# Attention products as column halves of TensorE, with the evacuation of a block moved to VectorE alone

## The edit

The two heads of a PV step become two matmuls with 64 columns each, into the lower and upper half of the partitions of one PSUM bank; two more matmuls with 64 columns of ones give the row sums of both heads in a second bank, in the same halves. The projection jobs and FFN products inside attention are split into the same column halves (those before attention, and the FFN of the last sequence, stay as they were). In a cell the second half of a projection job moves ahead of PV. DVE evacuates a closed block with one copy and one transpose over all 128 partitions; ACT makes no copies in attention. Waits on the row sums replace those on the second head's PV. V lies without gaps in SBUF.

```diff
-    vsb = sb("vsb", [128, NT * VW], BF16)
+    vsb = sb("vsb", [128, NT * D], BF16)
+    ones16 = sb("ones16", [128, DK], BF16)
...
+        def qkmm_heads(m, lo, hi, b):
+            k, P = m % TPP, m // TPP
+            qb, w = k // 2, k % 2
+            for c in range(lo, hi):
+                for h in range(2):
+                    o = (w * DC + c) * 128 + 64 * h
+                    ins = e.matmul(bank(b)[64 * h:64 * h + 64, :], wqk[P % 2][:, o:o + 64],
+                                   uT[:, c * S + qb * 512:c * S + qb * 512 + 512],
+                                   start=(c == 0), stop=(c == DC - 1), skip_group_check=True)
...
-            e.matmul(bank(4 + x % 3)[:, sg:512],
-                     vsb[:, j * VW + p * 192 + 64 * h:j * VW + p * 192 + 64 * h + 128],
-                     PT[I % NPT][:, 512 * h + sg:512 * h + 512],
-                     start=(j == 0), stop=last(i),
-                     skip_group_check=True).then_inc(s_done, 1)
+            for h in range(2):
+                ins = e.matmul(bank(4 + x % 3)[64 * h:64 * h + 64, sg:512],
+                               vsb[:, j * D + (2 * p + h) * DK:j * D + (2 * p + h + 1) * DK],
+                               PT[I % NPT][:, 512 * h + sg:512 * h + 512],
+                               start=(j == 0), stop=last(i), skip_group_check=True)
+            ins.then_inc(s_pv, 1)
+
+        def rowsum(s, i):
...
+            x = 2 * group(s, i) + 1
+            if j == 0 and x >= 3:
+                e.wait_ge(s_pvev, x - 2)
+            for h in range(2):
+                ins = e.matmul(bank(4 + x % 3)[64 * h:64 * h + 64, sg:512], ones16[:, :],
+                               PT[I % NPT][:, 512 * h + sg:512 * h + 512],
+                               start=(j == 0), stop=last(i), skip_group_check=True)
+            ins.then_inc(s_sum, 1)
...
+                k = job_at(u, 1)
+                if k is not None:
+                    qkmm_heads(s * NTIL + k, DC // 2, DC, 7)
                 if u >= 2:
-                    pv(s, 2 * u - 4, 0, s_pva)
-                    pv(s, 2 * u - 3, 0, s_pva)
-                    pv(s, 2 * u - 4, 1, s_pvb)
-                    pv(s, 2 * u - 3, 1, s_pvb)
+                    pv(s, 2 * u - 4)
+                    pv(s, 2 * u - 3)
+                    rowsum(s, 2 * u - 4)
+                    rowsum(s, 2 * u - 3)
...
-                    qkmm(m, 0, DC // 2, 7)
-                k = job_at(u, 1)
-                if k is not None:
-                    qkmm(s * NTIL + k, DC // 2, DC, 7)
+                    qkmm_heads(m, 0, DC // 2, 7)
...
-                    ymm(q, x, 7)
+                    ymm_halves(q, x, 7)
...
-            e.copy(nrm[G % 2][r, :], bank(4 + x % 3)[r, :]).then_inc(s_pvc, 1)
...
-            e.transpose(rb[G % 2][l, :], bank(4 + x % 3)[l, :]).then_inc(s_pvev, 1)
+            e.tensor_copy(nrm[G % 2][:, :], bank(4 + x % 3)).then_inc(s_pvev, 1)
+            e.wait_ge(s_sum, I + 1)
+            e.transpose(rb[G % 2][:, :], bank(4 + (x + 1) % 3)).then_inc(s_pvev, 1)
...
-            e.reciprocal(rcp[0:64, :].unsqueeze(2), col[64:128])
-            e.reciprocal(rcp[64:128, :].unsqueeze(2), col[0:64]).then_inc(s_rc, 1)
+            e.reciprocal(rcp[:, :].unsqueeze(2), col).then_inc(s_rc, 1)
```

More of the change, by code:

```diff
@@ L24 @@
 NPAIR = NH // 2
-VW = 192 * NPAIR
 PERM64 = []
@@ L189, in build_program @@
     s_qk, s_qkev, s_rmul, s_rope = (sem(n) for n in ("qk_mm", "qk_ev", "rope_mul", "rope"))
-    s_s, s_exp, s_msk, s_pva, s_pvb, s_pvev, s_pvc, s_rc, s_rb, s_norm = (
-        sem(n) for n in ("s_mm", "exp", "mask", "pv_mmA", "pv_mmB", "pv_ev", "pv_copy", "l_rcp", "l_rb", "norm"))
+    s_s, s_exp, s_msk, s_pv, s_sum, s_pvev, s_rc, s_rb, s_norm = (
+        sem(n) for n in ("s_mm", "exp", "mask", "pv_mm", "sum_mm", "pv_ev", "l_rcp", "l_rb", "norm"))
     s_womm, s_x1, s_bn2, s_st2, s_ln2, s_rs2, s_t, s_zb, s_acc, s_ztr, s_zT = (
@@ L287, in qkmm @@
         def qkmm(m, lo, hi, b):
-            p, k = (m % NTIL) // TPP, m % TPP
-            P = m // TPP
+            k, P = m % TPP, m // TPP
             qb, w = k // 2, k % 2
@@ L295, in qkmm @@
                                start=(c == 0), stop=(c == DC - 1))
+            if hi == DC:
+                ins.then_inc(s_qk, 1)
+        def qkmm_heads(m, lo, hi, b):
+            k, P = m % TPP, m // TPP
+            qb, w = k // 2, k % 2
[5 more added lines that the diff above has]
+                                   start=(c == 0), stop=(c == DC - 1), skip_group_check=True)
             if hi == DC:
@@ L313, in scores, with pv @@
             ins.then_inc(s_s, 1)
-        def pv(s, i, h, s_done):
+        def pv(s, i):
             p, qb, j = STEPS[i]
@@ L318, in pv @@
             sg = max(0, j - 4 * qb) * 128
[L319 to L323, removed]
+            x = 2 * group(s, i)
+            e.wait_ge(s_exp, I + 1)
+            if diag(i):
+                e.wait_ge(s_msk, s * NDIAG + DIAG_AT[i] + 1)
             if j == 0 and x >= 3:
                 e.wait_ge(s_pvev, x - 2)
-                e.wait_ge(s_pvc, x - 2)
-            e.matmul(bank(4 + x % 3)[:, sg:512],
-                     vsb[:, j * VW + p * 192 + 64 * h:j * VW + p * 192 + 64 * h + 128],
-                     PT[I % NPT][:, 512 * h + sg:512 * h + 512],
-                     start=(j == 0), stop=last(i),
-                     skip_group_check=True).then_inc(s_done, 1)
+            for h in range(2):
[5 more added lines that the diff above has]
+        def rowsum(s, i):
+            p, qb, j = STEPS[i]
+            I = s * NS + i
+            sg = max(0, j - 4 * qb) * 128
+            x = 2 * group(s, i) + 1
[6 more added lines that the diff above has]
+            ins.then_inc(s_sum, 1)
         def womm(s, t):
@@ L355, in ztr @@
                 e.wait_ge(s_pvev, 2 * (n // NT + 1) * NG)
-                e.wait_ge(s_pvc, 2 * (n // NT + 1) * NG)
             transposes(bank16(4 + n % 2), zb[n % 2]).then_inc(s_ztr, 1)
@@ L408, in ymm, with ymm_halves @@
                      start=True, stop=True).then_inc(s_y, 1)
+        def ymm_halves(q, x, b):
+            t, nb = x // 2, x % 2
+            if x == 0:
+                e.wait_ge(s_hev, (q + 1) * NQB)
+                e.wait_ge(s_sel, 2 * (q + 1))
+            for h in range(2):
+                o = t * 128 + 64 * h
+                ins = e.matmul(bank(b)[64 * h:64 * h + 64, :], hT[0:97, o:o + 64],
+                               wupsel[0:97, nb * 512:(nb + 1) * 512],
+                               start=True, stop=True, skip_group_check=True)
+            ins.then_inc(s_y, 1)
         e.wait_ge(s_id, 16)
@@ L502, in vev @@
             e.wait_ge(s_vmm, n + 1)
[L503 to L506, removed]
+            e.copy(vsb[:, t * D:(t + 1) * D], bank(2 * (n % 2), 2)).then_inc(s_vev, 1)
         def softmax(s, i):
@@ L513, in softmax @@
             if I >= NPT:
-                e.wait_ge(s_pvb, I - NPT + 1)
+                e.wait_ge(s_sum, I - NPT + 1)
             src = bank(2 * (I % 2), 2).rearrange("p (h f) -> p h f", h=2)[:, :, sg:512]
@@ L589, in scalar_program @@
                 e.wait_ge(s_sel, 2 * s)
[L590 to L598, removed]
+            for i in range(NS):
+                softmax(s, i)
             for t in range(NT):
@@ L651, in qkev, with pvev @@
                          ropeA[:, qb * 512:qb * 512 + 512]).then_inc(s_qkev, 1)
-        def pvev(s, i, h, s_done):
+        def pvev(s, i):
             I, G = s * NS + i, group(s, i)
-            x = 2 * G + h
-            e.wait_ge(s_done, I + 1)
-            if h == 0 and G >= 2:
+            x = 2 * G
+            e.wait_ge(s_pv, I + 1)
+            if G >= 2:
                 e.wait_ge(s_norm, G - 1)
-            if h == 0 and s > 0 and i == 3:
+            if s > 0 and i == 3:
                 e.wait_ge(s_sel, 2 * s)
-            l = slice(64 - 64 * h, 128 - 64 * h)
-            e.transpose(rb[G % 2][l, :], bank(4 + x % 3)[l, :]).then_inc(s_pvev, 1)
+            e.tensor_copy(nrm[G % 2][:, :], bank(4 + x % 3)).then_inc(s_pvev, 1)
+            e.wait_ge(s_sum, I + 1)
+            e.transpose(rb[G % 2][:, :], bank(4 + (x + 1) % 3)).then_inc(s_pvev, 1)
         def sums(G):
@@ L699, in norm2 @@
                 e.wait_ge(s_norm, (s + 1) * NG)
-                e.wait_ge(s_pvb, (s + 1) * NS)
+                e.wait_ge(s_sum, (s + 1) * NS)
             e.tensor_scalar(t32[n % 2][:, :], x_tile(s, t)[:, :], mv2[n % 2][:, 0:1],
@@ L773, in vector_program @@
         e.memset(epsc[:, 1:2], EPS * EPS).then_inc(s_cst, 1)
-        e.memset(vsb[:, :].rearrange("p (t b c) -> p t b c", b=3, c=64)[:, :, 1:2, :],
-                 1.0).then_inc(s_cst, 1)
+        e.memset(ones16[:, :], 1.0).then_inc(s_cst, 1)
         stats1(0)
@@ L828, in vector_program @@
                 if closes(u - 2):
-                    pvev(s, 2 * u - 3, 0, s_pva)
-                    pvev(s, 2 * u - 3, 1, s_pvb)
+                    pvev(s, 2 * u - 3)
             for t in range(NT):
@@ L896, in normalise @@
             e.wait_ge(s_rb, G + 1)
```

(1 more changed line is left out.)

## The computation

```python
u = layernorm(x)
q, k, v = split(einsum("bsd,ed->bse", u, W_qkv))       # 16 heads of 64
scores = einsum("bhqd,bhkd->bhqk", rope(q), rope(k)) / 8
attn = softmax(where(causal, scores, -inf), axis=-1)
x = x + einsum("bsd,ed->bse", einsum("bhqk,bhkd->bhqd", attn, v), W_o)
z = layernorm(layernorm(x))                            # with gains and biases
idx = argmax(softmax(batchnorm(mean(z, 1)) @ Wr + br)) # one expert per sequence
gate = softmax(...)[idx]
h = relu(z @ W_down[idx] + b_down[idx])
out = x + gate * (h @ W_up[idx] + b_up[idx])
```

## Where the time went without the edit

| | before |
|---|---|
| time, median of 3 runs | 2317.06 us (2315.09 to 2342.2) |
| profiled execution: time / span of its slowest core | 2316.56 us / 2315.0 us |
| granted TensorE clock, mean of the slowest core | 0.969 |
| PE busy | 2015.4 us (87%), 10696 matmuls |
| weight loads (PEld) busy | 823.6 us (36%), 10696 loads |
| ACT busy | 1474.5 us (64%), of it exps 1084.9 us and copies of PV outputs 147.6 us |
| DVE busy | 1198.7 us (52%), of it transposes of row sums 182.8 us |
| POOL busy | 1206.7 us (52%) |
| PV matmuls (L327) | 2560, mean 353 ns |
| projection matmuls for q and k (L292) | 2048, mean 381 ns |

### Profiler output for the unedited kernel

The page is one execution under the profiler, slowest core; times in us unless marked ns, Lnnn a source line. Parts: engine busy times, 40 slices in busy tenths (PEclk is TensorE's granted clock), DMA queues, the critical chain, the costliest instruction groups (busy, mean ns, idle before and its releaser), DMA issues.

```text
span 2315.0 us, 39786 instructions; the slowest of 8 cores (2304.9 to 2315.0 us)
## 1 busy us (share of the span) xinstructions
PE 2015.4 (87%) x10696; PEld 823.6 (36%) x10696; DVE 1198.7 (52%) x2256; ACT 1474.5 (64%) x2011; POOL 1206.7 (52%) x1300
## 2 busy tenths in 40 slices
PE   3989989888989999989898999998988899999895
PEld 1423333334433333334442333332444233333342
DVE  4534444449544445546844445543874454444484
ACT  1268878865337777786434777778542677777760
POOL 0166766635056666653406666664422666666361
PEclk9999999999999999999999999999999999999995
DMA  8101000176402112139521112216841122111704
GB/s 184 55 10 19 10 10 10 45 183 201 128 14 61 47 46 57 54 97 268 165 82 28 46 50 70 65 38 139 271 137 46 28 66 63 55 47 37 193 27 155
DMA packets 52610, 191.49 MB, mean 83 GB/s; under 512 B 6446, under 2 KB 6574, under 8 KB 52146
## 3 DMA queue, kind: packets, MB, share of 16 engines
q1 hardware_dynamic: 42482, 153.27, 19.4%
q0 software_dynamic: 9920, 35.68, 10.0%
HBM read 163.75 MB, written 58.72 MB: 96 GB/s over the span
## 4 chain that ended last, share of the span: by engine, by line
PE 52%; DVE 20%; issue 11%; ACT 7%; POOL 7%; DMA 2%; DVEq 1%; ACTq 0%; SPq 0%; POOLq 0%
PE ps L327 15%; PE ps L292 14%; PE ps L309 9%; PE ps L280 8%; ACT PT L517 6%; DVE qks L649 5%; DVE t1b L650 4%; POOL qks L875 3%; DVE xu L681 2%; PE ps L343 2%; DVE st6b L687 2%; PE ps L258 1%; DVE st6b L688 1%; DVE t L701 1%; PE ps L396 1%
## 5 line engine op out<-in xcount | busy, mean ns | idle before, releaser
L517 ACT ACTIVATE PT<-ps 128x1024 bf16<-128x1024 f32 (+3 forms) x1280 | 1084.9, 894 | 386.2 <-PE ps L309 329.7
L327 PE MATMUL ps<-PT,vsb 128*128 128x512 bf16 (+3 forms) x2560 | 596.5, 353 | 6.1 <-POOL PT L891 4.9
L292 PE MATMUL ps<-uT,wqkb 128*128 128x512 bf16 x2048 | 522.5, 381 | 56.3 <-DVE t1b L650 53.3
L875 POOL TENSOR_TENSOR qks<-qks,ropeB_s 128x512 f32<-128x512 f32 x256 | 328.1, 1281 | 350.7 <-DVE t1b L650 350.7
L891 POOL TENSOR_SCALAR_AFFINE_SELECT PT<-PT 128x256 bf16<-128x256 bf16 x512 | 201.2, 408 | 253.8 <-ACT PT L517 253.1
L662 DVE STREAM_TRANSPOSE rb<-ps 64x512 f32<-64x512 f32 x256 | 182.8, 714 | 289.0 <-PE ps L327 284.2
L327 PEld LDWEIGHTS ps<-PT,vsb 128*128 128x128 bf16 x2560 | 205.4, 97 | 293.5 <-issue 175.5
L292 PEld LDWEIGHTS ps<-uT,wqkb 128*128 128x128 bf16 x2048 | 187.0, 98 | 305.5 <-issue 122.2
L309 PE MATMUL ps<-qk1q,qk1k 64*128 64x512 bf16 (+3 forms) x1280 | 206.3, 357 | 66.0 <-ACT PT L517 62.5
L649 DVE LOAD_MASK_SELECT qks<-ps x256 | 3.0, 12 | 500.1 <-PE ps L292 414.1
L280 PE MATMUL ps<-wvb,uT 128*128 128x512 bf16 x1024 | 242.7, 393 | 0.9 <-issue 0.9
(11 more groups left out here) (95 smaller groups left out, 1672.8 us busy)
## 6 DMA issues: line engine op xcount, KB each, us to landing
xa<-x SPq DMA_DIRECT2D x64, 512.0 KB, 4.8
xu<-x SPq DMA_DIRECT2D x50, 512.0 KB, 11.5
xr<-x_d SPq DMA_DIRECT2D x48, 512.0 KB, 4.6
out<-xr SPq DMA_DIRECT2D x48, 512.0 KB, 3.0
x_d<-xu SPq DMA_DIRECT2D x42, 512.0 KB, 5.4
wqkb<-wqk POOLq DMA_DIRECT2D x32, 512.0 KB, 7.6
wvb<-wv POOLq DMA_DIRECT2D x16, 512.0 KB, 17.1
wob<-wo POOLq DMA_DIRECT2D x16, 512.0 KB, 18.3
```

What stands on the lines that cost most here:

```text
L292: ins = e.matmul(bank(b), wqk[P % 2][:, (w * DC + c) * 128:(w * DC + c + 1) * 128], uT[:, c * S + qb * 512:c * S + qb * 512 + 512], start= ...
L327: e.matmul(bank(4 + x % 3)[:, sg:512], vsb[:, j * VW + p * 192 + 64 * h:j * VW + p * 192 + 64 * h + 128], PT[I % NPT][:, 512 * h + sg:512 ...
L517: e.activation(dst, src, AF.Exp, bias=-CSHIFT, scale=0.125).then_inc(s_exp, 1)
L875: e.tensor_mul(qks[m % 2][:, :], qks[m % 2][:, :], ropeB[:, qb * 512:qb * 512 + 512]).then_inc(s_rmul, 1)
```

## On the chip

Change in run time: -3.2%.

The changed kernel takes 2250.96 and 2251.34 us against a median of 2317.06 us before, 66 us less. The ratio is 0.9682, with a 95% interval of 0.9581 to 0.9784; the runs before in it include one of 2342.2 us, and against their median the ratio is 0.9716. The profiled execution took 2250.96 us, the span of its slowest core is 2249.4 us and the granted clock there 0.974 (before 0.969).

What follows compares the result with a forecast made beforehand. The prediction took attention to be bound by TensorE most of the time, with some waits for exps and DVE. It summed 2317 - 76 (pairs with projections) - 18 (last pairs) + 20 (extra loads and starts) = 2243 us, range 2175 to 2390.

Steps and rivals of the forecast that it cites:

- Column halves run side by side: TensorE in attention: column halves run side by side as row halves do, so a pair of halves stands for two matmuls.
- Turns between shapes: TensorE in attention: the array shape changes as often as before; a turn costs about 0.1 us.
- The last head pairs: The 4 head pairs without projections, bound by ACT: all 4.6 us of ACT copies go in each, 18 us.
- the saving in the 28 pairs with projections: Head pairs that carry projections: 2.7 us of TensorE's waits saved in each of 28, 76 us.
- the waits: TensorE's waits for exps and DVE in attention: 19.4/5 = 3.9 us per head pair, 2.7 us of them taken as saved.
- DVE trades four narrow instructions for two wide ones, about even: DVE in attention: four narrow instructions become two wide ones, at about even cost.
- the allowance of 20 us: TensorE: 20 us added to the time for the extra weight loads and starts.
- The way to slower: TensorE's second-half weight loads not hidden: 0.05 us per pair, 218 us, about 2460 us; slower by over 2% had chance 0.27.

## Review

### Why the prediction was right, and where its sum was not

The forecast was 2243 us, in a range of 2175 to 2390; 2251 us was measured, 66 us off the old time where 74 were forecast.

**What caused the gain.** Freeing ACT of its copies is the main cause: with two ACT copies per block put back into the changed kernel, and nothing else, it took 2296 us, so 45 of the 66 us hang on it. It pays only together with the column halves, as the kernel before with DVE making the copies was 61 us slower. The other 21 us belong to the rest of the change. They come with the new place of the projection's second half, ahead of PV: done alone in the old kernel, it brought 2317 to 2291 us. Adding column halves to that, copies still on ACT, gave 2296, and moving the copies to DVE as one wide copy gave 2251. The parts are not independent: with ACT relieved, the new place was worth 13 us, as the changed kernel with the half behind PV again took 2264.

**Column halves run side by side.** The prediction took two halves to cost one full matmul. That held: two halves take about 0.22 us (0.89 us for eight), as a full-width matmul did. The Trainium skill, "TensorEngine Tiling (Array Packing)", Theoretical Speedup, gives up to twice the speed where a dimension is at most 64; the trace agrees for columns.

**Turns between shapes.** The prediction had as many turns as before. That held because projections and FFN products became halves too. With these back at full width the kernel took 2281 us, 30 us more, with no longer waits: a turn from a full-width projection to a PV half took 0.1 us, and 20 more turns in a head pair cost 1.05 us net. The Trainium skill, "TensorEngine Tiling (Array Packing)", Key Properties, says that changing the tiling mode drains TensorE; the trace fits it, with those 0.1 us.

**The last head pairs.** The prediction gave 18 us for four pairs without projections, by eight copies of 0.576 us taken from ACT in each. They gave 22 us (42.25 to 36.76 us each), and with ACT's copies put back they took 42.16 us again.

**The step that was mis-sized** is the saving in the 28 pairs with projections: 76 us, less 20 us for extra loads and starts on TensorE, so 56 net. They gave 44 us. Two errors partly cancel in it, so it is partly luck that the whole sum came as close as 74 to 66.

The first is the waits. The prediction added up all waits of TensorE, for exps and for DVE, and let 2.7 of 3.9 us a pair vanish. In 280 us inside attention the waits that the profile lists went only from 24.7 to 19.9 us, from 4.3 to 3.3 us a pair. "DVE trades four narrow instructions for two wide ones, about even" was near enough for its busy time (178.8 to 166.6 us in one sequence's attention, with two transposes and two reciprocals of a block, 1.9 us, becoming a copy, a transpose and a reciprocal, 1.6 us). It missed the order: copy and transpose stand in DVE's program ahead of the evacuation of the projection's bank, which left 12 waits of 0.87 us there, 10.4 us in 280. DVE's two transposes had stood in the same spot, for as long. In the old kernel with only the projection's half moved they cost 0.3 us of waits, since the exps held TensorE (24.0 us); with ACT relieved the wait for DVE came to light. With the evacuation put ahead of the copy in the changed kernel, and nothing else, it took 2224 us, so this order had held back 27 us.

The second is the allowance of 20 us, for which nothing was seen. Outside the listed waits a middle pair (second to seventh) took 43.4 us after and 44.0 before (46.74 and 48.24 less 3.3 and 4.3). Column halves without the new place of the projection's half took 44.1 us, and the new place without the halves 43.4. So the halves cost about 0.1 us a pair at most, 3 us in 28. The new place saved 0.6 us a pair in short delays that the view of waits does not list and the prediction did not count; with the 1.0 us of listed waits this makes the 1.5 us by which a middle pair became shorter.

**The way to slower** in the prediction, weight loads of the second half not hidden (about 2460 us), did not happen: the time between the starts of two successive pairs of halves, about 0.22 us, stays that of one matmul.

**What the prediction did not see** is how close ACT's relief alone is to a loss. With ACT's copies handed to DVE as two copies of 64 partitions, in the old layout, the kernel took 2378 us, 61 us slower than before, though TensorE waited less for exps (11.3 to 5.6 us in 280 us): it waited 34.2 us for DVE instead of 13.4. The halves pay by filling all partitions, so that one copy and one transpose serve both heads.

### What to carry to other kernels

Where two engines hold the critical one in turn, removing one wait uncovers the other: the projection's new place alone took away the waits for DVE (13.4 to 0.3 us in 280) and doubled those for ACT (11.3 to 24.0). So price a relief together with what stands in the other engine's program order at that moment, not by busy time. When work moves to VectorE, whose copy took as long for 64 partitions as for 128 here (688 and 692 ns), lay the data over all partitions first. Keep the number of shape turns on TensorE as it was; 20 more in a head pair cost 30 us of 66 here.

### What the runs showed of the hardware that was not expected

A weight load of 64 columns was recorded no shorter than one of 128: 108 to 110 ns on average for PV, sums and projections in halves on the page after, 97 to 98 ns for full width before. The Trainium skill, "TensorE: Matmul & The Clock Gate", LDWEIGHTS, lets the time go with the number of columns, from which 64 / 1.2 = 53 ns is an estimate; these records do not show that for a single load. The two loads of a pair run at the same time, though: 670 loads of the projections, 109 ns each, kept the loader busy for 34.3 us in 240, about 51 ns a load. The doubled number of loads cost next to nothing here, since they overlap the matmuls.

DVE took as long for 64 partitions as for 128: transposes from PSUM 714 ns before and 706 ns after, copies 688 ns and 692 ns.
